# Even sequences held in reversed token order in an eight-level scan, so that one 128-column operand serves two sequences

## The edit

In each tile the first sequence is stored with its tokens reversed, the second in order. A left half-block of the first sequence then has the place, inside a pair of half-blocks, that a right half-block of the second has. A layout `scan` holds decay and w of the tile in one line of 1024; ACT copies (`keep_half`) the right decays of both sequences and the left w of both into one line of 512, `halves`, for each level, and POOL multiplies the other half in place, in two operations of 256 elements each (`decay`, `source`). In levels 0 to 6 two chunks are thus one operand of 128 columns: two transposes, two `score` products and two `mix` products a level, where there were four. To mask the q-k products of both sequences with one mask, DVE first merges them (`merged`), and POOL cuts them in two operations (levels 0 to 2 and 3 to 6) where there were seven. The cost of the mirror elsewhere: the projection of w is made in two halves of 256 columns, the convolution runs the other way in one sequence, the mean square's denominators go through PE with an anti-diagonal matrix (`anti`), and some operands are read backwards. The diagonal of `mix_own` is written by four multiplications with the identity in place of one predicated copy.

```diff
@@ POOL @@
-                        pool.tensor_tensor(grown(level(i, k + 1), k), grown(level(i, k), k),
-                                           block_ends(level(i, k), k), ALU.mult).then_inc(grow_done, 1)
-
-                    def cut(k):
-
-                        pool.tensor_tensor(a_lev[:, k].rearrange("p c (n h) -> p c n h", h=2 ** k),
-                                           chunk_odd(a_own[:, :, :], k), mask_all(k), ALU.mult).then_inc(cut_done, 1)
+                        h = 2 ** k
+                        at_least(pool, keep_done, i.times(7, k + 1))
+                        if k == 0:
+                            at_least(pool, tok_full, i.times(1, 1))
+                        else:
+                            at_least(pool, decay_done, i.times(7, k))
+                            at_least(pool, source_done, i.times(7, k))
+                        line = scan[:, i.u, :]
+                        pool.tensor_tensor(walk(line, 0, (2 * h, P // h), (TT + h, 2), (1, h)), packed(half(i, k)[:, 0:SEQ], k),
+                                           walk(line, h, (2 * h, P // h), (TT - 1, 2), (0, h)), ALU.mult
+                                           ).then_inc(decay_done, 1)
+                        pool.tensor_tensor(walk(line, SEQ, (2 * h, P // h), (TT + h, 2), (1, h)),
+                                           packed(half(i, k)[:, SEQ:TT], k),
+                                           walk(half(i, k), 2 * h - 1, (2 * h, P // h), (1 - 2 * h, 2), (0, h)), ALU.mult
+                                           ).then_inc(source_done, 1)
+
+                    def cut(low, high):
+
+                        n = high - low
+                        pool.tensor_tensor(walk(a_lev[:, low], 0, (NS * P, n), (1, NS * P)),
+                                           walk(a_own[:, 2], 0, (0, n), (1, NS * P)),
+                                           walk(masks[:, low, 0], 0, (NS * P, n), (1, NS * P)), ALU.mult
+                                           ).then_inc(cut_done, 1)
...
-                    grow(b, 2)
+                    grow(b, 1)
+                    if b is not None:
+                        at_least(pool, merged, b.times(1, 1))
+                        at_least(pool, x_full, b.times(LV))
+                        cut(0, 3)
                     if c is not None:
                         at_least(pool, et_read, c.times(1, 1))
                         at_least(pool, mix_full, c.times(LV))
                     weigh(0)
-                    for k in range(1, LV):
-                        if k + 2 < LV - 1:
-                            grow(b, k + 2)
-                        if b is not None and k < 7:
-                            at_least(pool, x_full, b.times(LV))
-                            cut(k)
-                        weigh(k)
+                    grow(b, 2)
+                    weigh(1)
+                    if b is not None:
+                        cut(3, 7)
+                    for k in range(3, 7):
+                        grow(b, k)
+                        weigh(k - 1)
...
+                    weigh(6)
+                    weigh(7)
                     grow(a, 0)
-                    if a is not None:
-                        at_least(pool, own_read, a.times(1, 1))
-                        at_least(pool, x_full, a.times(LV, 1 - LV))
-                        cut(0)
-                    grow(a, 1)
@@ DVE @@
-                        dve.scalar_tensor_tensor(ms[:, :], lb[:, 0:NC], 1.0 / P, den_eps[:, :], ALU.mult, ALU.add
-                                                 ).then_inc(ms_ready, 1)
+                        dve.scalar_tensor_tensor(ms[:, NS:NC], lb[:, NS:NC], 1.0 / P, den_eps[:, NS:NC], ALU.mult, ALU.add)
+                        dve.tensor_scalar(ms[:, 0:NS], lb[:, 0:NS], 1.0 / P, None, ALU.mult).then_inc(ms_ready, 1)
+                    if b is not None:
+
+                        at_least(dve, own_read, b.times(1, 1))
+                        dve.sem_inc(mix_seen, 1)
+                        dve.copy_predicated(a_own[:, 2:4, :], walk(below[:, :], 0, (0, NS), (1, P)).bitcast(U32),
+                                            a_own[:, 0:2, :]).then_inc(merged, 1)
...
-                        dve.copy_predicated(mix_own[:, :, :], ident_all().bitcast(U32),
-                                            own_mix[:, :].unsqueeze(2).broadcast_to([P, NC, P])).then_inc(diag_done, 1)
+                        for ch in range(NC):
+                            last = dve.tensor_scalar(mix_own[:, ch, :], ident[:, :], own_mix[:, ch:ch + 1], None, ALU.mult)
+                        last.then_inc(diag_done, 1)
@@ ACT @@
-                        act.activation(carried(level(i, k + 1), k), carried(level(i, k), k), ACT.Copy
-                                       ).then_inc(carry_done, 1)
+                            at_least(act, decay_done, i.times(7, k))
+                            at_least(act, source_done, i.times(7, k))
+                        act.activation(packed(half(i, k), k), moved(i, k), ACT.Copy).then_inc(keep_done, 1)
...
                     tap(W)
-                    carry(b, 1)
-                    carry(b, 2)
+                    keep_half(b, 1)
...
+                    turned(0)
+                    keep_half(b, 2)
                     tap(K)
-                    carry(b, 3)
                     turned(1)
@@ PE @@
-                        for n, ch in enumerate(range(NC) if k < 7 else range(0, NC, 2)):
-                            last = pe.transpose(lb[:, cols(n)], level(b, k)[:, 1, cols(ch)], ident[:, :])
+                        for n in range(NS):
+                            last = pe.transpose(lb[:, cols(n)], left(b, k, n), ident[:, :])
...
-                            for ch in range(NC):
-                                turned_w = w_tok[:, b.u % 2, ch, :] if k == 0 else lT[:, k % 3, ch, :]
-                                last = pe.matmul(xb[0][:, cols(ch, P // 2)], turned_w, a_lev[:, k, ch, :], start=True, stop=True)
+                            for n in range(NS):
+                                last = pe.matmul(xb[0][:, cols(n)], lT[:, k % 3, n, :], a_lev[:, k, n, :],
+                                                 start=True, stop=True)
...
-                        for n in range(NC if k < 7 else NS):
-                            ch, wide = (n, P // 2) if k < 7 else (2 * n, P)
-                            last = pe.matmul(xb[1][:, cols(n, wide)], level(c, k)[:, 1, cols(ch)], eP[:, k, cols(n, wide)],
+                        for n in range(NS):
+                            last = pe.matmul(xb[1][:, cols(n)], left(c, k, n if k < 7 else 1 - n), eP[:, k, cols(n)],
                                              start=True, stop=True)
...
-                        at_least(pe, lev_read, 7 * d.upto(2))
+                        at_least(pe, lev_read, 8 * d.upto(2))
+                        at_least(pe, den_ready, d.times(1, 1))
                         for ch in range(NC):
-                            last = pe.matmul(lb[:, ch:ch + 1], o_sq[:, cols(ch)], ones[:, :], start=True, stop=True)
+                            if ch < NS:
+                                pe.matmul(lb[:, ch:ch + 1], anti[:, :], den_eps[:, 1 - ch:2 - ch], start=True, stop=False)
+                            last = pe.matmul(lb[:, ch:ch + 1], o_sq[:, cols(ch)], ones[:, :], start=(ch >= NS), stop=True)
```

More of the change, by code:

```diff
@@ L164, in tensor, with scalar @@
                 first_then_loop(pe, group)
-            def scalar(self, act, banks, then=None):
+            def scalar(self, act, banks, then=None, mirrored=False):
                 def group(g):
@@ L207, in attention @@
         beta = sb("beta", [P, H, NCH])
-        masks = sb("masks", [P, 7, P // 2])
+        masks = sb("masks", [P, 7, 2, P])
+        below = sb("below", [P, P])
         ones = sb("ones", [P, 1])
+        anti = sb("anti", [P, P])
         normw = sb("normw", [P, 1])
@@ L223, in attention @@
         vT = sb("vT", [P, 2, TT])
-        level0 = sb("level0", [P, NP, 2, TT])
-        levels = sb("levels", [P, 2, LV - 1, 2, TT])
+        scan = sb("scan", [P, NP, 2 * TT])
+        halves = sb("halves", [P, 2, LV - 1, TT])
         w_sq = sb("w_sq", [P, NC, P])
@@ L297, in attention @@
         y_full, y_read = sem("y_full"), sem("y_read")
[L299 to L309, removed]
         def walk(ap, offset, *dims):
@@ L313, in walk, with moved, half, packed @@
                            ap=[list(ap.ap[0])] + [list(d) for d in dims])
[L315 to L328, removed]
+        def moved(i, k):
+            return walk(scan[:, i.u, :], 0, (2 ** (k + 1), TT // 2 ** (k + 1)), (TT + 2 ** k, 2), (1, 2 ** k))
+        def half(i, k):
+            return halves[:, i.u % 2, k, :]
+        def packed(ap, k):
+            return ap.rearrange("p (n two h) -> p n two h", two=2, h=2 ** k)
+        def picked(ap, k):
+            return walk(ap, 0, (2 ** (k + 1), P // 2 ** k), (SEQ + 2 ** k, 2), (1, 2 ** k))
+        def not_picked(ap):
```

(66 more changed lines are left out.)

149 lines of the change are left out of this document (79 added, 70 removed).

## What the kernel has to compute

```python
for t in range(256):                       # state Sk, Sv is 128 x 128
    gt = exp(g_t); bw = beta_t * w_t       # gt: decay per memory slot
    Sk = Sk * gt + outer(k_t, bw)
    Sv = Sv * gt + outer(bw, v_t)
    a = softmax(SCALE * q_t @ Sk)
    o_t = a @ Sv
```

## The kernel as it stood

| | before |
|---|---|
| time, median of 3 (lowest to highest) | 2759.13 us (2758.16 to 2761.75) |
| the profiled execution's span | 2759.3 us |
| PE busy | 2552.5 us (93%), 15488 matmuls |
| DVE busy | 1910.0 us (69%) |
| ACT busy | 1715.2 us (62%) |
| POOL busy | 1463.5 us (53%) |
| one PE transpose of w (`turn`), 128x128 | 278 ns, x1664 |
| one ACT copy of a level (`carry`), 128x512 | 630 ns |
| one DVE tap of the convolution, 128x510 | 737 ns |

### Profiler output for the unedited kernel

The page is one execution under the profiler, slowest core; times in us unless marked ns, Lnnn a source line. Parts: engine busy times, 40 slices in busy tenths (PEclk is TensorE's granted clock), DMA queues, the critical chain, the costliest instruction groups (busy, mean ns, idle before and its releaser), DMA issues. The chain is left out here.

```text
span 2759.3 us, 53911 instructions
## 1 busy us (share of the span) xinstructions
PE 2552.5 (93%) x15488; PEld 1986.1 (72%) x15488; DVE 1910.0 (69%) x4556; ACT 1715.2 (62%) x3869; POOL 1463.5 (53%) x1644
## 2 busy tenths in 40 slices
PE   6999999999999999999999999999999998589999
PEld 4777777777777777777878777877777777345555
DVE  3788786868687878787878787877787784761111
ACT  3777776767676767676767676767776772331111
POOL 2666665656566656666666565656565663110000
PEclk9999999999999999999999999999999996699999
DMA  1000000000000000000000000000000000100000
GB/s 46 6 8 8 7 8 5 8 6 9 6 7 8 5 10 4 11 4 11 4 11 4 11 4 11 4 11 4 11 4 11 4 1 1 49 0 8 8 8 8
DMA packets 47070, 24.73 MB, mean 9 GB/s; under 512 B 18305, under 2 KB 45441, under 8 KB 46721
## 3 DMA queue, kind: packets, MB, share of 16 engines
q1 hardware_dynamic: 46720, 20.55, 2.8%
HBM read 18.44 MB, written 2.10 MB: 7 GB/s over the span
## 5 line engine op out<-in xcount | busy, mean ns | idle before, releaser
L517 DVE SCALAR_TENSOR_TENSOR conv<-pj,taps,conv 128x510 f32<-128x510 f32 (+2 forms) x768 | 567.4, 739 | 37.2 <-ACT conv L700 30.2
L450 POOL TENSOR_TENSOR levels<-levels 128x512 f32<-128x512 f32 x384 | 459.3, 1196 | 172.1 <-ACT levels L689 167.6
L856 PE MATMUL pj<-normT,w_in 128*128 128x512 f32 x1024 | 502.9, 615 | 1.7 <-DVE conv L517 1.7
L887 PEld LDWEIGHTS xb<-a_lev,lT 128*128 128x128 f32 x3072 | 393.6, 197 | 127.7 <-issue 121.0
L906 PE MATMUL xb<-eP,levels 128*128 128x64 f32 (+1 forms) x3328 | 443.6, 276 | 4.7 <-DVE mix_own L553 4.7
L906 PEld LDWEIGHTS xb<-eP,levels 128*128 128x128 f32 x3328 | 420.6, 197 | 6.9 <-DVE mix_own L553 6.6
L887 PE MATMUL xb<-a_lev,lT 128*128 128x64 f32 x3072 | 402.1, 275 | 6.7 <-ACT lT L721 3.1
L553 DVE COPY_PREDICATED mix_own<-masks,xb 128x256 f32<-128x256 uint32 x448 | 233.9, 522 | 183.1 <-PE xb L906 182.9
L455 POOL TENSOR_TENSOR a_lev<-a_own,masks 128x256 f32<-128x256 f32 x448 | 353.8, 790 | 1.3 <-ACT a_own L785 1.3
L462 POOL TENSOR_TENSOR eP<-eT,levels 128x256 f32<-128x256 f32 x448 | 332.0, 747 | 0.0
L532 DVE TENSOR_TENSOR part<-xb,levels 128x256 f32<-128x256 f32 x448 | 188.6, 421 | 158.4 <-PE xb L887 150.1
(11 more groups left out here) (128 smaller groups left out, 4550.6 us busy)
## 6 DMA issues: line engine op xcount, KB each, us to landing
w_in<-in_L_attn_Ww SPq DMA_DIRECT2D x16, 128.0 KB, 2.2
w_in<-in_L_attn_Wk SPq DMA_DIRECT2D x16, 128.0 KB, 2.8
w_in<-in_L_attn_Wq SPq DMA_DIRECT2D x16, 128.0 KB, 2.2
w_in<-in_L_attn_Wv SPq DMA_DIRECT2D x16, 128.0 KB, 2.2
wo_raw<-in_L_attn_Wo SPq DMA_DIRECT2D x16, 128.0 KB, 2.1
out<-resid SPq DMA_DIRECT2D x4, 512.0 KB, 2.9
resid<-in_L_attn_hidden_states SPq DMA_DIRECT2D x1, 1536.0 KB, 8.1
wf<-in_L_attn_Wf SPq DMA_DIRECT2D x16, 64.0 KB, 1.9
```

Of the source, the lines that this page charges most:

```text
L450: pool.tensor_tensor(grown(level(i, k + 1), k), grown(level(i, k), k), block_ends(level(i, k), k), ALU.mult).then_inc(grow_done, 1)
L517: dve.scalar_tensor_tensor(dst[:, :, back:], src[:, :, :SEQ - back], taps[:, n, KW - 1 - back:KW - back], dst[:, :, back:], ALU.mult, ALU. ...
L856: last = pe.matmul(pj[n % 2][:, :], w_in[:, n, k, :], normT[:, k, cols(a.u, TT)], start=(k == 0), stop=(k == KT - 1))
L887: last = pe.matmul(xb[0][:, cols(ch, P // 2)], turned_w, a_lev[:, k, ch, :], start=True, stop=True)
```

## Timing with the edit

Slower: a run takes 7.2% more time than it did.

The kernel after takes 2952.61 us (2947.2 to 2965.08), the kernel before in the same session 2760.44 us (2758.16 to 2767.66): a ratio of 1.072, 95% interval 1.0676 to 1.0764. The change makes the kernel 7% slower.

What follows compares the result with a forecast made beforehand. The prediction took PE to bound attention, at 33.95 us busy of 35 us. Most of DVE's 4.8 us a step of waits, less 3.4 us given back, left 1.4 us; 67 steps gave 94 us, so 2665 us, range 2540 to 2775 us.

Steps and rivals of the forecast that it cites:

- PE is the bound where the change acts: In attention: PE, busy 33.95 us of 35 us, about one step, was taken as the bound, ahead of DVE at 29.41 us.
- The gain forecast for it: In the levels: DVE's waits for PE, 4.8 us a step, were mostly to be gained.
- PE falls to about 18 us a step: On PE: 56 fewer instructions save 15 us, ten transposes 2.8 us, 1.5 us comes back; PE stops being the bound.
- The merge costs what the cheaper diagonal saves: On DVE: merge cost and diagonal saving cancel, so DVE keeps about 28 to 29 us of work a step.
- A wait of some 2 us a step for the denominators comes in: Mean square: its products wait for denominators that DVE makes last, so DVE stands still some 2 us.
- The levels' chain now alternates between ACT and POOL, and that is given back: In the levels: keep_half 0.63 us, then two multiplications of some 0.79 us each, no longer beside the copy.
- POOL's in-order queue: On POOL: its in-order queue was said to end the step; no separate size given.
- 3.4 us a step given back: Per step: the new waits and the ACT-POOL chain return 3.4 us of the gain, leaving 1.4 us.
- The rival named in the prediction: ACT-POOL chain and later cut bind a step at 36 us, perhaps a 0.50 clock: 2800 us; chance of slower 0.22.

## Review

### Why the prediction was wrong

**Main cause.** The relief of PE was real, and two things that came with it cost more. The largest single one is the order in POOL's queue. `weigh` is POOL's product of a level's decays with the exponentials of the tile in softmax, which PE needs for its `mix`; the change put it behind the growing of a level for another tile. From 1000 to 2000 us of the kernel after, PE waited 120.3 us for weighed exponentials, 4.6 us a step; in the kernel before it did so once in the whole span, for 1.9 us. With the two swapped and nothing else changed that wait fell to 33.3 us, and the kernel took 2761.73 us in place of 2952.61 us, 191 us less.

The second is what DVE does between the levels, and it is worth nearly as much. With the diagonal written by one predicated copy again the kernel took 2816.85 us, 136 us less. With the products that brought the denominators through PE left out as well it took 2769.59 us, 183 us less. With these two and the order undone, all three, it took 2574.06 us, 0.9352 of the kernel before. These runs are from different sessions, in which the kernel before took 2739.94 to 2760.44 us, so a difference of 20 us between them says nothing.

Point by point:

- *PE is the bound where the change acts.* Right. With the products of the kernel before halved and nothing else touched, it fell from 2739.94 us to 2468.5 us. The gain forecast for it, most of the 4.8 us a step that DVE waited for PE, was right: the step went from 35.29 us to 30.75 us. (That run left out half of the w's, and kept the transposes of the kernel before.)
- *PE falls to about 18 us a step.* Wrong, though the forecast's sum did not use it. After the change PE is busy 311.49 us of 400 us, 29.9 us of a step of 38.40 us, and with its relief alone 364.52 us of 400 us. The forecast multiplied instructions by their mean duration, but matmuls overlap: eight of 64 columns, 274 ns each by their mean, run in 1.00 us, and four of 128 columns in 0.61 to 0.71 us. A level's product thus saves 0.3 to 0.4 us, not 1.1 us.
- *The merge costs what the cheaper diagonal saves.* This step failed. The merge costs 0.45 us, but the diagonal did not get cheaper, and no row had shown that it would. Four multiplications by the identity take 925 ns each and 3.46 us a step together (90.0 us in 26 steps), where the predicated copy took 1.58 us. The shortest of them takes 0.27 us; beside POOL they get long, as the last section shows.
- *A wait of some 2 us a step for the denominators comes in.* Mis-sized. DVE waits 1.9 us a step there after the change, but it had waited 1.25 us before. Leaving out the products with the anti-diagonal matrix, and PE's wait with them, was worth 47 us with the diagonal undone too. Alone it gave 2930.98 us in a single run, not clearly less than the change, since most of the 0.77 us a step that it won between the levels came back in the loop (0.55 us). At 2 us a step the term was 134 us.
- *The levels' chain now alternates between ACT and POOL, and that is given back.* The mechanism was the wrong one. With the diagonal and the denominators undone, freeing ACT's copies from POOL's multiplications gave 2773.31 us where it had been 2769.59 us. In the kernel after, ACT's copies wait for POOL only 2.9 us in 26 steps. POOL does wait for ACT's copies, 312.8 us, but with ACT freed it waited as long as without: the copies come at their place in ACT's queue. What lengthened the loop was the place of another tile's work in POOL's queue: with the weighing moved ahead, the same kernel fell by 196 us. The forecast named POOL's in-order queue, but read it for its length and its own chain, not for who stands behind whom. Freeing ACT was not tried on top of the new order, where ACT waits for POOL 24.8 us in 31 steps.
- *3.4 us a step given back.* Mis-sized: from the kernel with PE's relief alone to the change it is 38.40 - 30.75 = 7.65 us a step. Weighing behind growing is 3.1 us of it (the loop over the levels fell from 23.76 to 20.63 us without it, and from 24.42 to 21.27 us with the other two undone), and the stretch between the levels 3.5 us (14.64 to 11.15). The rival named in the prediction, 2800 us by a later cut and the chain between ACT and POOL, had the sign but not the size, and its chain was not the cause; the later cut was not tried alone.

Left open: with all three undone the kernel is still 106 us above the relief of PE alone, 1.7 us a step, all in the loop (21.27 to 19.56 us). There, in 31 steps, PE waits for POOL's cut 49.2 us ahead of its matmuls and 61.6 us ahead of its weight loads (much the same time, seen twice), and the longer serial work of the levels is a candidate too; neither was tried alone. The granted PE clock was not isolated either. From 1000 to 1400 us it is 0.98 before, 0.93 after, 1.00 with the relief alone and 0.98 with all three undone. In the kernel after, a projection of four instructions took 1.88 us at a granted clock of 1.00 (2.4 GHz), and 3.00 us at 1416.04 us, where the clock averaged 0.62, mostly its lower level of 1.2 GHz; in the 4 us ahead of that one PE was busy for 2.88 us.

### What to carry to other kernels

When several tiles share an engine's queue, ask of each instruction what stands ahead of it and what that waits for. Work whose inputs are ready belongs ahead of work that waits for another engine, above all where a third engine waits for the ready one. Take the saving of a PE change from how long groups of matmuls run in the timeline, not from count times mean. And run the hoped-for relief alone first, even with part of the computation left out: here it showed in one run that some 271 us were there, and so that the change's own side costs were the thing to look for.

### What the runs showed of the hardware

DVE instructions that touch no more data than others got long where POOL ran beside them. In the kernel after, one of the four multiplications of the diagonal started 0.04 us behind POOL's cut of 1.80 us and took 1.84 us. The four, from DVE's timeline:

```profile
1439.06 0.94 DVE L631 TENSOR_SCALAR mix_own<-ident,own_mix 128x128 f32<-128x128 f32 x2
...
1439.92 1.84 DVE L631 TENSOR_SCALAR mix_own<-ident,own_mix 128x128 f32<-128x128 f32 x1
...
1441.69 0.83 DVE L631 TENSOR_SCALAR mix_own<-ident,own_mix 128x128 f32<-128x128 f32 x1
```

and POOL's:

```profile
1439.17 0.75 POOL L481 TENSOR_TENSOR scan<-halves 128x256 f32<-128x256 f32 x1
1439.88 1.80 POOL L489 TENSOR_TENSOR a_lev<-a_own,masks 128x768 f32<-128x768 f32 x1
1441.64 0.78 POOL L498 TENSOR_TENSOR eP<-eT,halves 128x256 f32<-128x256 f32 x1
```

From 1439.2 us on each multiplication ends within 0.1 us of the POOL instruction that was running when it began, and so do 80 of the 104 between 1000 and 2000 us. Their duration goes from 273 to 1855 ns (median 791). It works both ways: with the predicated copy put back, DVE's copy of 512 began first in one step (1299.74 us, 0.75 us), and POOL's multiplication, begun 0.11 us later, took 1.19 us where its median is 0.72 us. The same copy has a median of 747 ns in that kernel and of 1608 ns in the kernel before, where each of its 29 copies from 1000 to 2000 us began while a POOL multiplication was running. So part of the 136 us that the diagonal was worth is where in POOL's work it falls, not its own length.

The Trainium skill, page "SBUF — State Buffer", section "SBUF: two separate sides", states that VectorE and GpSimd share one pair of ports as an exclusive lock, for a VectorE instruction that reads two inputs from SBUF (beside a GpSimd instruction that reads SBUF) or runs in a mode that uses two ports: who starts first has the pair for the whole instruction, and "the other fully blocks". The trace agrees with it here, in both directions, by the 1.84 us beside the 1.80 us and by the 1.19 us.

Not every long DVE instruction fits it. The predicated copies of `mix`, which read their mask from SBUF and their data from PSUM, have a median of 446 ns in the kernel after and took up to 1309 ns. The longest, and the POOL instruction beside it:

```profile
1023.93 1.31 DVE L594 COPY_PREDICATED mix_own<-masks,xb 128x256 f32<-128x256 uint32 x1
...
1023.72 2.37 POOL L489 TENSOR_TENSOR a_lev<-a_own,masks 128x1024 f32<-128x1024 f32 x1
```

That copy ended 0.85 us before the cut did, so it was slowed and not shut out to the end. The change joined seven cuts of 0.79 us into two of 1.80 and 2.36 us; what this joining costs DVE is not known, since it was not undone alone.
